# Reordering the copies, low parts and second products of a seven-product feed-forward stage

## What was changed

In the step loop VectorE's `lo_part` of `SP2` (S2 and S4) goes behind the sum that becomes C22 in both parts of the feed-forward, and the copy into `gP` waits for the low part of `SP1` and the sums alone. In the ternary part ScalarE copies P1 of the next step ahead of the third block's activation (`g21`). The ternary second products run slab by slab: both `jj` of a slab for one piece `p`, then the next piece; the wait for the low parts of both `jj` stands ahead of the slab.

```diff
 # ff_tensor, second products
-                    for jj in range(JQ):
-                        if F == 0 or jj % 2 == 0:
-                            t.wait_ge(rg[s % RING], 16 * (s // RING + 1))
-                        w = ring_[:, (s % RING) * 1024 + (jj % 2) * 512 * F:(s % RING + 1) * 1024]
-                        t.wait_ge(h_lo, 4 * (q * JQ + jj) + (1, 4, 2, 3, 3, 1, 4)[i])
+                    for j0 in range(0, JQ, 1 + F):
+
+                        t.wait_ge(rg[s % RING], 16 * (s // RING + 1))
+                        for jj in range(j0, j0 + 1 + F):
+                            t.wait_ge(h_lo, 4 * (q * JQ + jj) + (1, 4, 2, 3, 3, 1, 4)[i])
                         for p in range(NP):
-                            if jj == 0 and i:
+                            if j0 == 0 and i:
                                 t.wait_ge((c_s, c_s, c_12a, c_11, c_22a, c_22)[i - 1], NP * q + p + 1)
-                            for pi, (hl, wl) in enumerate(((0, 0), (1, 0)) if F else ((0, 0), (1, 0), (0, 1))):
-                                hb = ((jj * 2 + hl) * 7 + HSLOT[i]) * 512 + p * 128
-                                m = t.matmul(bank(dst[p]), hq[:, hb:hb + 128], w[:, wl * 512:wl * 512 + 512],
-                                             ...
+                            for jj in range(j0, j0 + 1 + F):
+                                w = ring_[:, (s % RING) * 1024 + (jj % 2) * 512 * F:(s % RING + 1) * 1024]
+                                for pi, (hl, wl) in enumerate(((0, 0), (1, 0)) if F else
+                                                              ((0, 0), (1, 0), (0, 1))):
+                                    hb = ((jj * 2 + hl) * 7 + HSLOT[i]) * 512 + p * 128
+                                    m = t.matmul(bank(dst[p]), hq[:, hb:hb + 128],
+                                                 ...
...
 # ff_scalar
                         hi_part(jj, gP, 0, 2)
+                        if F and jj + 1 < JQ:
+                            seed(q, qq, jj + 1)
                         sc.wait_ge(f_p[5], n + 1)
                         act(g21, bank(B), j + 16, F)
                         sc.wait_ge(h_g, 4 * n + 3)
                         hi_part(jj, g21, 2, 1)
-                        if jj + 1 < JQ:
+                        if not F and jj + 1 < JQ:
                             seed(q, qq, jj + 1)
 # ff_vector
                         lo_part(jj - 1, SP1, 3, 2)
+                    if jj == JQ:
                         v.wait_ge(h_hi, 4 * n)
                         lo_part(jj - 1, SP2, 5, 2)
                     if jj < JQ:
                         v.wait_ge(f_p[3], n + 1)
                         if n:
-                            v.wait_ge(h_lo, 4 * n)
+                            v.wait_ge(h_lo, 4 * n - 1)
+                            v.wait_ge(h_sm, 2 * n)
                         v.tensor_copy(gP[:, 0:512], bank(B)).then_inc(h_u, 1)
                         v.wait_ge(f_p[2], n + 1)
                         v.wait_ge(h_u, 2 * n + 2)
                         v.tensor_tensor(gP[:, 0:512], bank(C), gP[:, 0:512], ALU.add).then_inc(h_c, 1)
+                        if jj:
+                            v.wait_ge(h_hi, 4 * n)
+                            lo_part(jj - 1, SP2, 5, 2)
                         pull(wk, pulls(F, g, qq, "b"))
```

More of the change, by code:

```diff
@@ L1542, in ff_tensor @@
                         for p in range(NP):
-                            if jj == 0 and i:
+                            if j0 == 0 and i:
                                 t.wait_ge((c_s, c_s, c_12a, c_11, c_22a, c_22)[i - 1], NP * q + p + 1)
-                            for pi, (hl, wl) in enumerate(((0, 0), (1, 0)) if F else ((0, 0), (1, 0), (0, 1))):
-                                hb = ((jj * 2 + hl) * 7 + HSLOT[i]) * 512 + p * 128
-                                m = t.matmul(bank(dst[p]), hq[:, hb:hb + 128], w[:, wl * 512:wl * 512 + 512],
-                                             start=(i in (0, 4) and jj == 0 and pi == 0),
-                                             stop=(jj == JQ - 1), skip_group_check=True)
@@ L1550, in ff_tensor @@
-                            if F == 0 and qq == 0 and jj == JQ - 1 and i in (2, 4, 5):
+                            for jj in range(j0, j0 + 1 + F):
[4 more added lines that the diff above has]
+                                    m = t.matmul(bank(dst[p]), hq[:, hb:hb + 128],
+                                                 w[:, wl * 512:wl * 512 + 512],
+                                                 start=(i in (0, 4) and jj == 0 and pi == 0),
+                                                 stop=(jj == JQ - 1), skip_group_check=True)
@@ L1552, in ff_tensor @@
+                            if F == 0 and qq == 0 and j0 == JQ - 1 and i in (2, 4, 5):
                                 if q == 0 and i == 2:
@@ L1556, in ff_tensor @@
                                              start=False, stop=True, skip_group_check=True)
-                            if jj == JQ - 1:
+                            if j0 == JQ - 1 - F:
                                 m.then_inc(g_p[i], 1)
-                        if F == 0 and jj < JQ - 1 or F and jj == 1:
+                        if j0 < JQ - 1 - F:
                             m.then_inc(w_used, 1)
-                        if F == 0 or jj % 2 == 1:
-                            s += 1
+                        s += 1
         def low_rank(t, g, q):
```

## The computation

```python
def attention_layer(x):            # linear attention, then an exact-GELU feed-forward
    ...
    attn_out = layernorm(ctx @ Wo + bo + x)
    h = gelu(attn_out @ W1 + b1)                      # 1024 -> 4096
    return layernorm(h @ W2 + b2 + attn_out)          # 4096 -> 1024

def ternary_layer(x):              # weights rounded to -1, 0, 1, times a scale per row
    h = bitlinear(x, w_fc) + gate * (x @ v.T @ fast_b.T @ u.T)
    r = maximum(h, 0.0)
    return bitlinear(r * r, w_proj)

x = x + attention_layer(layernorm(x))
x = x + ternary_layer(layernorm(x))
```

## The kernel as it stood

| | before |
|---|---|
| median of 3 runs | 3257.2 us |
| profiled execution, its own time | 3258.04 us |
| its span on the slowest core | 3256.5 us |
| TensorE matmuls busy | 2838.9 us (87%) |
| VectorE busy | 1967.6 us (60%) |
| ScalarE busy | 1167.8 us (36%) |
| mean granted TensorE clock of the cores | 0.948 to 0.955 |
| TensorE first products (L1516) waiting for the copy of P1 (L1618) | 101.5 us, 41 times |
| TensorE first products waiting for VectorE's copy into gP (L1837) | 34.0 us, 36 times |
| the same two after 2000 us | 61.1 us, 33 times; 19.0 us, 26 times |
| TensorE second products (L1547) waiting for ScalarE's bank copies (L1671) | 53.3 us, 14 times |

### Its profile

The page is one execution under the profiler, slowest core; times in us unless marked ns, Lnnn a source line. Parts: engine busy times, 40 slices in busy tenths (PEclk is TensorE's granted clock), DMA queues, the critical chain, the costliest instruction groups (busy, mean ns, idle before and its releaser), DMA issues.

```text
span 3256.5 us, 44292 instructions; the slowest of 8 cores (3214.3 to 3256.5 us)
## 1 busy us (share of the span) xinstructions
PE 2838.9 (87%) x12785; PEld 1237.3 (38%) x12785; DVE 1967.6 (60%) x2676; ACT 1167.8 (36%) x1710; POOL 656.8 (20%) x1043
## 2 busy tenths in 40 slices
PE   6899979979699999888898888788978888899896
PEld 2444434434234444333343333333333333344342
DVE  5888644557465767553777464653767665444545
ACT  2444335543243434330413242332442542423431
POOL 2444201112132222211132111111113013000003
PEclk9999989989899999999899999899988999999998
DMA  8887527665987777699565656596445449322223
GB/s 214 239 215 222 164 80 253 231 244 183 211 258 237 233 243 237 185 196 278 158 216 178 181 155 177 153 202 174 144 144 158 121 145 205 114 66 71 75 64 119
DMA packets 425951, 581.72 MB, mean 179 GB/s; under 512 B 224834, under 2 KB 284522, under 8 KB 423666
## 3 DMA queue, kind: packets, MB, share of 16 engines
q1 hardware_dynamic: 345472, 306.19, 36.1%
q0 software_dynamic: 80192, 272.68, 26.0%
q10 hardware_dynamic: 50, 0.02, 0.0%
HBM read 360.12 MB, written 169.37 MB: 163 GB/s over the span
## 4 chain that ended last, share of the span: by engine, by line
PE 39%; DVE 16%; DMA 14%; issue 12%; ACT 10%; SPq 7%; POOL 1%; DVEq 1%; ACTq 0%; POOLq 0%
PE ps L1547 14%; PE ps L1516 11%; PE ps L1206 10%; SPq L1398 5%; DMA fcp<-mkt 3%; DMA pjp<-mkt 2%; DVE hq L1778 2%; PE ps L1259 2%; ACT hq L1604 1%; DVE cac L1876 1%; DVE quad L379 1%; ACT mkt L357 1%; ACT g L1598 1%; ACT gP L1598 1%; DVE SP L1794 1%
## 5 line engine op out<-in xcount | busy, mean ns | idle before, releaser
L1516 PE MATMUL ps<-xo,ring 128*128 128x512 bf16 x4480 | 1053.4, 394 | 200.2 <-ACT ps L1618 101.5
L1547 PE MATMUL ps<-ring,hq 128*128 128x512 bf16 x4480 | 1000.9, 385 | 96.0 <-ACT ps L1671 53.3
L1516 PEld LDWEIGHTS ps<-xo,ring 128*128 128x128 bf16 x4480 | 443.1, 101 | 799.6 <-issue 330.7
L1547 PEld LDWEIGHTS ps<-ring,hq 128*128 128x128 bf16 x4480 | 438.2, 99 | 649.9 <-issue 152.6
L1876 DVE TENSOR_TENSOR cac<-ps,cac 128x512 f32<-128x512 f32 x352 | 221.4, 684 | 197.5 <-PE ps L1547 190.2
L281 ACT CAST mkt<-quad 128x512 bf16<-128x512 f32 x240 | 144.7, 614 | 323.9 <-DVE quad L468 119.1
L244 DVE TENSOR_TENSOR mkt<-quad,mkt 128x512 bf16<-128x512 f32 x240 | 174.3, 727 | 71.3 <-ACT mkt L281 71.1
L379 DVE TENSOR_TENSOR quad<-quad,thr 128x512 f32<-128x512 f32 x128 | 87.9, 686 | 207.3 <-ACT quad L358 190.6
L357 ACT ACTIVATE mkt<-quad 128x512 bf16<-128x512 f32 x128 | 79.1, 618 | 316.6 <-DMA fcp<-mkt 173.1
L1604 ACT CAST hq<-SP 128x1024 bf16<-128x1024 f32 x128 | 133.1, 1044 | 136.6 <-DVE SP L1790 82.3
L1778 DVE TENSOR_TENSOR hq<-gP,hq 128x1024 bf16<-128x1024 f32 x64 | 78.4, 1224 | 162.6 <-ACT hq L1604 162.6
(11 more groups left out here) (206 smaller groups left out, 3381.0 us busy)
## 6 DMA issues: line engine op xcount, KB each, us to landing
ring<-w1p SPq DMA_DIRECT2D x224, 256.0 KB, 3.8
ring<-w2p SPq DMA_DIRECT2D x224, 256.0 KB, 4.5
w1p<-mkt POOLq DMA_DIRECT2D x112, 256.0 KB, 5.1
w2p<-mkt POOLq DMA_DIRECT2D x112, 256.0 KB, 4.9
xop<-mkt POOLq DMA_DIRECT2D x112, 256.0 KB, 3.9
ring<-fcp SPq DMA_DIRECT2D x224, 128.0 KB, 2.1
ring<-pjp SPq DMA_DIRECT2D x112, 256.0 KB, 2.8
xs<-x SPq DMA_DIRECT2D x32, 512.0 KB, 6.1
```

The source lines that it names most:

```text
L1516: m = t.matmul(dst, w[:, wl * 512 + k * 128:wl * 512 + k * 128 + 128], xo[:, ((i * 2 + xl) * 4 + k) * 512:((i * 2 + xl) * 4 + k + 1) * 512 ...
L1547: m = t.matmul(bank(dst[p]), hq[:, hb:hb + 128], w[:, wl * 512:wl * 512 + 512], start=(i in (0, 4) and jj == 0 and pi == 0), stop=(jj == J ...
```

## Forecast, written ahead of the run

The prediction took a ScalarE-VectorE ring, not TensorE, to bound the ternary steps. About 15 us (second half), 11 (first), 2 or 3 (dense) and 1 (pairing) sum to about 29 us, giving 3228 us, between 3214 and 3246.

## Timing with the edit

Run time went down by 0.95%.

The changed kernel takes 3232.4 us in the median against 3256.33 us of the kernel before, in eight runs of each; the ratio of times is 0.9905 (95% interval 0.9879 to 0.9932), so about 31 us less (22 to 39). Three of the eight runs after and one of the eight before were slow (2% or more above the fastest of their kernel); the ratio leaves them out, while the medians, which lie 24 us apart, include them. The profiled execution took 3236.71 us, its span on the slowest core 3235.2 us. TensorE's matmuls are busy for 2838.4 us (2838.9 us before): no work went away, only waits.

A forecast was written before the change was run, and what follows sets the result against it.

The forecast's parts named there:

- the ring: Ternary steps: ScalarE and VectorE wait on each other and set the pace, 15.54 us from one sum C22 to the next.
- not the bound of these steps: Ternary steps: TensorE, though busiest, does not set the pace; it waits 1.48 us and 0.77 us a step.
- The size of the move: Ternary steps: one low part, 1.27 us, leaves the ring for VectorE's idle 4.07 us; period near 14.3 us.
- 24 steps: Ternary part: gain counts three times a quarter; about 15 us in the second token half, perhaps 11 in the first.
- The copy of P1 only changes places: Ternary steps, ScalarE: the 0.58 us copy stays in the ring; TensorE's wait moves to the copy out of the second product.
- Pairing: Ternary second products: same matmuls, start still waits for ScalarE's bank copies, which come no sooner; gain about 1 us.
- The dense part: Dense steps: mostly held by TensorE, so the change may give only 2 or 3 us.
- The way to the other side: Dense part, first ternary half: delayed preparation makes weights late, 1 us in 44 steps, giving 3286 us; slower by over 0.2%: 0.05.
- the sum of 29 us: Whole kernel: forecast total gain from both ternary halves, the dense steps and pairing, about 29 us.

## Review

### Why the prediction was right, and where a term missed

The main cause: in a ternary step ScalarE and VectorE wait for each other in a ring, and a 1.22 us subtraction of VectorE (the low part of S2 and S4) lay in it. Moved behind the sum C22 that ScalarE waits for, into time in which VectorE stood idle, it shortens the usual step from 15.54 to 14.36 us. With this one move alone the second ternary token half fell from 488.4 to 473.9 us and the time by 0.71% (0.47 to 0.95%); the whole change gives 472.9 us and 0.95% (0.68 to 1.21%).

That the ring is closed shows where one engine hands over to the other. In the kernel before, VectorE begins its sums 0.17 us after ScalarE's last activation of the step has ended:

```profile
2948.18 0.63 ACT L1600 ACTIVATE g<-g 128x512 f32<-128x512 f32 x1
```

```profile
2948.98 0.69 DVE L1789 TENSOR_TENSOR SP<-g,gP 128x512 f32<-128x512 f32 x1 [1.23 <-ACT g L1600]
```

ScalarE in turn begins the next step 0.10 us after the end of VectorE's sum C22, and within its own share of this step neither stands idle for more than 0.11 us at a time. The shares in the traces, as means over all eight cores of the 12 steps of the second half that have a low part ahead of them (three in each of four quarters):

| us | ScalarE, to the end of its last activation | VectorE, from its sums to the end of C22 | the two hand-overs | step |
|---|---|---|---|---|
| before; early copy of P1 alone; second products in pairs alone | 7.91 | 7.53 | 0.27 | 15.71 |
| subtraction moved alone; with pairs as well; whole change | 7.95 | 6.28 | 0.26 | 14.49 |

The three kernels of each row agree to the hundredth. Twelve steps of 1.22 us less are 14.6 us.

- That TensorE, at 87% busy, was not the bound of these steps: right. Its two waits per step, 1.48 us for the copy of P1 and 0.77 us for the copy into gP, were idle time that the ring left over. The Trainium skill, in "Perfetto Trace Analysis", section "Optimization Strategy", says to find the gaps on the engine in question and make what they wait for start sooner. The trace agrees only in part: doing just that to the longer gap, with the copy of P1 ahead of the third block and nothing else, left a wait of 1.44 us at the next product but one and the step at 15.54 us, while the same advice applied to ScalarE's gap of 3.02 us ahead of its first activation leads to the subtraction that mattered.
- The size of the move: the forecast was 1.27 us a step and a period near 14.3 us. Measured are 1.18 us and 14.36 us in the usual step, with single steps of up to 14.69 us (16.02 us before). For the subtraction itself the Trainium skill, in "VectorE: DVE Perf Modes", section "The TRN2 errata", gives (N + 151) / 0.96 ns for an fp32 `tensor_tensor` add over N elements; an estimate by that page is 1.224 us for 1024 elements. The trace agrees, with 1.22 us, though one operand and the output are bf16 here.
- 24 steps, 12 in each token half: about 15 us were forecast for the second token half and 11 us for the first. Measured were 15.5 and 12.4 us for the whole change, the second half's 14.5 us by the subtraction alone. The work of weight preparation in the first half did not eat the gain: in the session of the experiments that half took 533.9 and 535.9 us without the move, 525.3 and 522.7 us with it.
- The copy of P1 only changes places: right. Alone it gave a ratio of 1.0015 (0.9991 to 1.0038), and the wait stood again where forecast, at the copy out of the second product (17.0 us in the second half with the early copy alone, 1.1 us before).
- Pairing was put at about 1 us for the whole kernel, because the bank copies come no sooner. The reason held, with TensorE's wait for them at 1.83 us before and with pairs alone; the size was too small, since the second ternary half alone lost 1.8 us, in the matmuls themselves (41.60 us for 192 instead of 41.76) and behind the last of them (23.4 instead of 24.2 us to the end).
- The dense part was to give 2 or 3 us: this term missed. Its median is 1393.3 us after and 1390.8 us before; in the two other runs with the subtraction moved it is 1404.9 and 1405.9 us, in the two without 1399.0 and 1403.5 us, so no gain shows. TensorE's wait for the copy into gP did fall there, to 5.6 to 7.0 us in the median core from 16.7 to 18.5 us in the kernels without the move, but the wait for the copy into g rose, to 20.7 to 25.7 us from 17.2 to 19.3 us, and the time in which TensorE did no matmul stayed at 173 us in the median core before and after. So part of the wait moved on within the step; where the rest went is not shown. A gain or loss of up to some 10 us in this part can't be told from the spread of the cores.
- The way to the other side, a delay of weight preparation by the subtraction that now stands ahead of it, did not come in the first ternary half, where that preparation runs: it got shorter. The time given for that way, 3286 us by 44 steps of 1 us, was also counted too high: at three steps a quarter, as elsewhere in the forecast, the dense part and the first ternary half have 36, and 3257 + 36 - 15 is 3278 us.
- That the sum of 29 us came so near to the measured 31 us (22 to 39) is partly luck: the missing 2 or 3 us of the dense part were made up by pairs and by the first ternary half, and the interval would have held 25 or 35 us as well.

What stays open is why the dense part kept its length although one of its waits fell by some 10 us. The 1.5 us by which the second half is shorter without the early copy (471.4 against 472.9 us) are no cost of that copy: from the first product to the end it is 456.4 and 456.5 us.

### What to carry to other kernels

Where the busiest engine waits at several places in each step, measure the period of one instruction from step to step on each engine and follow the ring that closes on itself; a wait off that ring can be removed and come back at another place, as the one for the copy of P1 did. On the ring, look for work whose result nobody in the ring needs yet, and put it behind the instruction that the partner is waiting for, if its own engine has idle time there. A part-by-part run on the steadiest stage, read per stage and not from the total, then tells which of several edits did it: here the second ternary half, taken from its first product on, was the same within 1.2 us on all cores of the kernel before, while totals of single runs lay tens of us apart.

### What the runs showed that was not expected

In the usual step the ring gave back 1.18 us where 1.26 us went out of it (from the low part's start to the copy into gP it is 2.65 us before and 1.39 us after). TensorE has become part of the ring's limit: VectorE's sum of C12 now waits for the last product of the step. VectorE, whole change:

```profile
2920.50 0.69 DVE L1857 TENSOR_TENSOR g<-ps,g 128x512 f32<-128x512 f32 x1 [0.40 <-PE ps L1525]
...
2935.03 0.69 DVE L1857 TENSOR_TENSOR g<-ps,g 128x512 f32<-128x512 f32 x1 [0.57 <-PE ps L1525]
```

ScalarE's activation of C12 in the same two steps:

```profile
2921.29 0.72 ACT L1601 ACTIVATE g<-g,sfc 128x512 f32<-128x512 f32 x1
...
2935.82 0.72 ACT L1601 ACTIVATE g<-g,sfc 128x512 f32<-128x512 f32 x1
```

It begins 0.10 us after the end of the sum in both. In the kernel before the sum followed the work ahead of it without a wait, and the activation began 0.30 us after it:

```profile
2946.39 0.69 DVE L1847 TENSOR_TENSOR g<-ps,g 128x512 f32<-128x512 f32 x1
```

```profile
2947.38 0.71 ACT L1598 ACTIVATE g<-g,sfc 128x512 f32<-128x512 f32 x1
```

Counted from the start of the sum C22, the activation stood at 7.10 us before and stands at 7.17 and 7.34 us after, in steps of 14.36 and 14.54 us; that is nearly all of the time which the ring did not give back. More taken out of VectorE's and ScalarE's share would thus be paid back only in part; that was not tried.
